# Order of stores and loads in SyncE's queue of a four-layer graph network

## What was changed

The two conditional stores at the end of a step of SyncE's list become one: each step stores the graph two back, if it exists. The two stores behind the loop over the layers stay.

```diff
                     load_res(sp, g)
                     if exists(g.next()) and is_gat(g.next()):
                         flatten_d(sp, g.next())
-                    b, older = g.prev(), g.prev().prev()
-                    if is_gat(g) and is_gat(b) and is_gat(older):
+                    older = g.prev().prev()
+                    if exists(older):
                         store(sp, older)
-                    if exists(b) and (is_att(g) or is_att(b) or is_att(g.next())):
-                        store(sp, b)
```

## What the kernel has to compute

```python
def _L0_gnn_ref(feat_in, adj, W, b, w_src, w_dst, H_w, H_b):
    h = jnp.einsum('bnd,ade->bane', feat_in, W)
    th = jnp.tanh(h)
    attn = einsum(th, w_src) + swapaxes(einsum(th, w_dst), 2, 3)
    attn = softmax(where(~adj, -999.0, leaky(attn, 0.2)), axis=-1)
    feat_out = jnp.einsum('banm,bame->bane', attn, h) + b
    gate = jax.nn.sigmoid(feat_in @ H_w.T + H_b)
    return gate * elu(feat_out) + (1.0 - gate) * feat_in

def _L1_gnn_ref(seq_inputs, Wq, bq, Wk, bk, Wv, bv, Wf, bf, graph_mask):
    scores = jnp.einsum('bhqd,bhkd->bhqk', q, k) / np.sqrt(HEAD_SIZE)
    probs = jax.nn.softmax(scores + bias, axis=-1)
    ctx = jnp.einsum('bhqk,bhkd->bhqd', probs, v)
    return ctx @ Wf + bf

x = _layernorm(x + _L0_gnn_ref(x, adj, ...), axis=-1)
x = _layernorm(x + _L1_gnn_ref(x, ..., adj), axis=-1)
x = _layernorm(x + _L2_gnn_ref(x, adj, ...), axis=-1)
x = _layernorm(x + _L3_gnn_ref(x, adj, ...), axis=-1)
```

## The kernel as it stood

| | before |
|---|---|
| time, median of 3 | 2497.81 us (2494.86 to 2497.95) |
| the profiled execution: its time, its span | 2499.15 us, 2497.3 us |
| TensorE busy | 2337.7 us (94%) |
| VectorE busy | 2038.8 us (82%) |
| ScalarE busy | 1442.8 us (58%) |
| GpSimd busy | 1374.1 us (55%) |
| 560 to 1430 us, nearly all of it the attention layer: TensorE / VectorE / ScalarE busy | 776.92 / 531.50 / 458.52 us of 870 |
| granted TensorE clock there, share of full | 0.97 |

### Profiler output for the unedited kernel

The page is one execution under the profiler, slowest core; times in us unless marked ns, Lnnn a source line. Parts: engine busy times, 40 slices in busy tenths (PEclk is TensorE's granted clock), DMA queues, the critical chain, the costliest instruction groups (busy, mean ns, idle before and its releaser), DMA issues.

```text
span 2497.3 us, 72283 instructions
## 1 busy us (share of the span) xinstructions
PE 2337.7 (94%) x26721; PEld 1830.7 (73%) x26816; DVE 2038.8 (82%) x3661; ACT 1442.8 (58%) x2603; POOL 1374.1 (55%) x1329
## 2 busy tenths in 40 slices
PE   6899999996889999999999889999999999999995
PEld 4677778785667776767776568787878778787874
DVE  4999999996566565666666599999999999999997
ACT  3566666664555555555555456666666666666664
POOL 2576767775232332323232157676776777776776
PEclk9999999998999999999999999999999999999998
DMA  2222222221111111111111122222222222222221
GB/s 62 94 72 72 81 80 73 71 78 47 61 60 41 59 43 57 48 51 60 41 59 42 59 76 74 68 81 80 77 73 73 83 82 73 68 81 81 77 74 56
DMA packets 149888, 167.74 MB, mean 67 GB/s; under 512 B 45222, under 2 KB 149808, under 8 KB 149808
## 3 DMA queue, kind: packets, MB, share of 16 engines
q1 hardware_dynamic: 114992, 158.25, 19.9%
q10 hardware_dynamic: 34816, 8.40, 1.5%
HBM read 115.09 MB, written 50.33 MB: 66 GB/s over the span
## 4 chain that ended last, share of the span: by engine, by line
PE 62%; DMA 4%; ACT 4%; DVE 3%; issue 2%; POOL 1%; SPq 1%; ACTq 0%; DVEq 0%; POOLq 0%
PE ps_o L780 7%; PE ps_b L756 7%; PE ps_h L260 6%; PE ps_h L262 6%; PE ps_h L261 6%; PE ps_t L276 5%; DMA x_in<-x_kept 4%; PE ps_o L771 4%; PE ps_h L858 4%; PE ps_t L716 3%; PE ps_b L913 2%; PE ps_h L254 2%; PE ps_b L903 2%; PE ps_o L925 2%; ACT x_out L318 2%
## 5 line engine op out<-in xcount | busy, mean ns | idle before, releaser
L1396 DVE SCALAR_TENSOR_TENSOR buf_a<-ps_b,mask 128x512 f16<-128x512 f32 x1152 | 766.2, 683 | 46.8 <-PE ps_b L756 39.9
L780 PEld LDWEIGHTS ps_o<-buf_b,buf_a 128*128 128x128 f16 x9216 | 413.3, 97 | 85.5 <-DVE buf_a L1396 3.7
L780 PE MATMUL ps_o<-buf_b,buf_a 128*128 128x66 f16 x9216 | 450.4, 193 | 3.2 <-DVE buf_a L1396 3.2
L260 PE MATMUL ps_h<-w_hi,x_hi 128*128 128x384 f16 x1338 | 439.5, 328 | 9.8 <-DVE x_lo L1369 7.5
L756 PE MATMUL ps_b<-s_parts,pick 128*128 128x256 f16 x2304 | 440.4, 273 | 3.7 <-DVE buf_a L1396 3.5
L262 PE MATMUL ps_h<-w_hi,x_lo 128*128 128x384 f16 x1338 | 439.4, 328 | 0.0
L261 PE MATMUL ps_h<-w_lo,x_hi 128*128 128x384 f16 x1338 | 439.1, 328 | 0.0
L756 PEld LDWEIGHTS ps_b<-s_parts,pick 128*128 128x128 f16 x2304 | 203.2, 98 | 78.9 <-DVE buf_a L1396 4.5
L1100 ACT ACTIVATE x_hi<-ps_t 128x768 f16<-128x768 f32 x128 | 103.7, 810 | 253.0 <-PE ps_t L276 253.0
L1235 ACT ACTIVATE probs<-ps_b,row_max 128x256 f32<-128x256 f32 x384 | 150.6, 481 | 139.1 <-DVE row_max L1492 139.1
L302 POOL TENSOR_TENSOR var_eps<-mean_var,eps_whole 128x2 f32<-128x2 f32 x32 | 7.3, 229 | 405.0 <-DVE mean_var L296 405.0
(11 more groups left out here) (127 smaller groups left out, 5579.8 us busy)
## 6 DMA issues: line engine op xcount, KB each, us to landing
x_kept<-x_out SPq DMA_DIRECT2D x96, 384.0 KB, 2.5
x_in<-x_kept SPq DMA_DIRECT2D x96, 384.0 KB, 3.4
x_res<-x_kept SPq DMA_DIRECT2D x96, 384.0 KB, 3.2
x_in<-in_x SPq DMA_DIRECT2D x32, 384.0 KB, 3.4
x_res<-in_x SPq DMA_DIRECT2D x32, 384.0 KB, 3.2
out_x<-x_out SPq DMA_DIRECT2D x32, 384.0 KB, 2.4
mask<-in_adjT ACTq DMA_DIRECT2D x96, 64.0 KB, 1.9
pick<-s_parts SPq DMA_DIRECT2D x192, 6.0 KB
```

What stands on the lines that cost most here:

```text
L260: nc.tensor.matmul(dst, x_part, w_hi[:, w, k, :], start=(k == 0), stop=False)
L780: last = nc.tensor.matmul(sums[:, t, h % HALF].rearrange("p r e -> p (r e)"), w_att[:, h % NW, m, t * P:(t + 1) * P], vals[g.p][:, r, m, h ...
L1396: nc.vector.scalar_tensor_tensor(w_att[:, h % NW], ps_b[:, h % 2, :].rearrange("p (m n) -> p m n", m=NT), 0.0, mask[:, g.p], op0=ALU.is_lt ...
```

## Timing with the edit

New time over old: 0.9777, so faster.

| | before | after |
|---|---|---|
| time, median of 4 runs each | 2496.34 us (2491.21 to 2497.95) | 2439.84 us (2439.18 to 2440.70) |
| ratio after to before, 95% interval | | 0.9777 (0.9760 to 0.9794) |
| span of the profiled execution | 2497.3 us | 2437.4 us |
| TensorE busy in it | 2337.7 us | 2328.4 us |

The kernel became faster by 56.5 us between the medians; the two profiled spans differ by 59.9 us.

The account below looks back on a forecast made before the run. The prediction took TensorE to bound the attention layer, with waits for x as the removable part: 2497.8 - 49.8 = 2448.0 us, forecast as 2449 us, range 2438 to 2463 us.

Parts of the forecast that it names:

- What bounds the stage: Attention layer: TensorE carries the end; its largest wait is for x, 30 waits, 49.8 us, which goes to zero.
- One step ahead: SyncE's queue, attention layer: the load of x issued at 1011.00 us goes out about one step sooner.
- The gain passes the next wait: Third pair's scores, attention step: moved to about 1015.49 us, 0.9 us after VectorE's subtractions, so the 1.64 us passes through.
- The feared way back: Attention layer and borders: 49.8 us return at another wait, a result buffer is held 7.6 us; about 2505 us, slower 0.02.
- The sum: Whole kernel: 2497.8 us less the 49.8 us of waits for x gives 2448.0 us; forecast 2449.
- The mis-sized term: TensorE's waits for x, attention layer: about 30 steps at 1.66 us, 49.8 us of gain.

## Afterwards

### Why the prediction was right, and where its sum was short

**The main cause.** In the attention layer SyncE's in-order queue had the load of x for a coming step behind a store that waited for ScalarE. In one step of the kernel before ScalarE's result was complete at 1010.03 us, the load went out at 1011.00 us, and TensorE was ready for that x at 1013.23 us, sooner than the transfer could land (3.4 us from issue to landing in the median). TensorE stood still for x in nearly every step: 30 waits, 49.8 us, out of a span of 2497.3 us. With the load of x alone moved ahead of that store, and every store as before, the kernel took 2439.1 us, the same as the changed kernel's 2439.8 us. With the new stores but the load behind them, 36.6 us of those waits came back and it took 2484.4 us. It is the place of the load, and not of the store, that counts.

**What bounds the stage: right.** The forecast held that TensorE carries the end there and that its wait for x is all that the change can remove. After the change TensorE has no wait for x, and an attention step takes about 22.6 us instead of 24.3 (23 steps from 770.25 to 1329.76 us before, 23 from 772.12 to 1291.52 us after).

**One step ahead: right.** The load was forecast to go out about one step sooner. It now goes out 24.4 us ahead of its use, before 3.87 us.

**The gain passes the next wait: right.** The forecast gave the next scores 0.9 us behind VectorE's subtractions. Measured: the subtractions end at 999.53 us (998.12 plus 1.41), the scores begin at 1000.22 us, 0.69 us later and with no wait. The 0.2 us less than forecast are the two costs of a wait that the idle time leaves out (below). The feared way back, a new wait or a held buffer at the layer's borders, did not come: TensorE's longest wait in the layer is the same single 11.6 us as before.

**The sum: too small.** The forecast took the gain to be the idle time that the profile records, 49.8 us. The medians differ by 56.5 us and the profiled spans by 59.9 us: 50.6 us of idle time and 9.3 us of TensorE's busy time (2337.7 to 2328.4 us), for the same 26721 instructions. The forecast of 2449 us was thus 9 us above the measured 2439.8, inside its range of 2438 to 2463. The mis-sized term is the price of a wait. (The 1.66 us that the forecast gave to each of 30 steps is a mean that the one wait of 7.6 us lifts; the other 29 average 1.45 us. The total is not changed by that.)

The part with the waits, between two transposes of x near the two ends of the attention layer (594.79 to 1354.25 us before, 594.35 to 1291.52 us after), became 62.3 us shorter, 12.5 more than the waits. The rest of the kernel behind it took 2.8 us longer than before (1145.9 and 1143.1 us). The granted clock of the last 40 us of the span was 0.78 before and 0.67 after, which fits; it was not tested. Two things are in the 12.5 us:

- *A wait costs more than its idle time.* In the stream without a wait the transposes of x start 0.47 us after the start of the four in front of them (997.54 and 998.01 us). With a wait, as in the step of the kernel before at 1008 to 1017 us, those four are listed as busy for 0.63 us (1012.60 us) and the idle time counts from there: 0.16 us. The next scores then start 2.26 us behind the transposes of x instead of 2.21. The 23 steps of 24.3 and 22.6 us agree: they became 40.1 us shorter, of which 33.7 were idle time and 1.6 one slow stretch, so 4.8 us or 0.2 us a wait are left. For 30 waits that is an estimate of 6 us.
- *The granted clock fell behind some of the waits.* Four stretches in the middle of the layer ran below full clock before and none of them after. First the kernel before (us, busy us of PE, PEld, DVE, ACT and POOL with their instructions, granted clock, share of the DMA engines, GB/s):

```profile
660.00:680.00 20.00, 12.71 (x113) 8.64 (x116) 6.18 (x10) 4.65 (x10) 2.79 (x2) 0.83 0.31 99
700.00:720.00 20.00, 17.48 (x175) 13.19 (x176) 14.49 (x30) 10.65 (x21) 5.58 (x7) 0.91 0.20 65
740.00:760.00 20.00, 17.32 (x173) 12.34 (x174) 10.11 (x17) 7.93 (x17) 3.39 (x3) 0.91 0.21 63
940.00:960.00 20.00, 19.69 (x194) 14.23 (x197) 10.46 (x18) 9.41 (x19) 3.41 (x6) 0.91 0.02 4
```

and the kernel after:

```profile
660.00:680.00 20.00, 19.90 (x218) 15.63 (x217) 12.76 (x25) 12.01 (x25) 5.23 (x7) 1.00 0.18 54
700.00:720.00 20.00, 19.90 (x215) 15.32 (x212) 13.85 (x25) 10.95 (x23) 4.52 (x5) 1.00 0.20 59
740.00:760.00 20.00, 19.75 (x204) 15.04 (x206) 12.83 (x23) 11.85 (x23) 7.51 (x8) 1.00 0.21 62
940.00:960.00 20.00, 19.90 (x230) 15.96 (x229) 13.68 (x25) 12.01 (x25) 7.51 (x8) 1.00 0.20 62
```

The mean clock of a stretch mixes the two levels, 1.2 and 2.4 GHz. What the lower one cost is read from the distance between the transposes of x and the next scores, 2.26 us at full clock: behind three waits for x of 7.6, 2.4 and 2.0 us (transposes at 667.19, 744.64 and 939.95 us) it was 3.90, 3.25 and 3.89 us, together 4.3 us more. The fourth slow stretch began behind a wait of 1.98 us that was not for x (711.00 us) and that is there after the change too, at full clock. About 5 us for all four is an estimate from these.

With the single load behind the longest wait (7.6 us) moved ahead of eight other transfers, that wait fell to 1.24 us, the clock of its stretch rose from 0.83 to 1.00, and the same distance fell from 3.90 to 2.23 us. But in that kernel the other three stretches were at 1.00 as well, behind 29 waits of up to 2.1 us that it kept. So a wait of about 2 us does not always bring the clock down, and which of them does was not found.

The kernel with the new stores and the load behind them shows that the clock is not all. It has 30 waits for x, none of the four stretches was below 1.00, and still TensorE was busy for 2339.8 us, 11.4 more than after the change. Its clock was lower only at the layer's end:

```profile
1340.00:1360.00 20.00, 15.48 (x141) 9.87 (x142) 12.71 (x20) 11.45 (x20) 3.29 (x4) 0.91 0.09 24
1360.00:1380.00 20.00, 16.83 (x121) 10.41 (x120) 6.96 (x15) 5.60 (x12) 0.00 (x0) 0.83 0.01 3
1380.00:1400.00 20.00, 13.43 (x71) 7.20 (x68) 7.55 (x8) 6.03 (x12) 6.02 (x8) 0.69 0.24 78
```

The next 20 us were at 0.97. After the change the same work was at 0.91, 0.89, 0.85 and 1.00 (1300 to 1380 us). The shortfalls are 12.0 and 7.0 us, so the clock can explain at most 5.0 of the 11.4; the other 6.4 fit 0.2 us for each of 30 waits.

The Trainium skill, TensorE: Matmul & The Clock Gate, in "What's actually happening" of Part 1, says that the array's clock is gated to half or full by how busy TensorE has lately been. This trace agrees: behind the 7.6 us wait a 128x384 projection took 0.52 us instead of 0.33. The Trainium skill, DMA: Bandwidth & Descriptors, in "Anatomy of one DMA — SWDGE (gpsimd) path", says that a semaphore wait takes place on the issuing sequencer before the transfer is dispatched. The trace agrees for SyncE's queue: before, the load of x was issued 0.66 or 0.94 us after the store that had waited for ScalarE.

### What to carry to other kernels

In an in-order issue queue, ask of each load what waits stand in front of it, and put a store that waits for the latest result behind the loads of coming steps, or store an older result. A queue that waits for most of its time is no fault in itself; here it still waits 431.9 us for residual buffers, and the kernel with the load of x moved alone, which has next to none of these waits (3.3 us), is no faster. When a wait in a dense stream of matmuls is priced, count its idle time as a lower bound: here the stretch with the waits gave back 62.3 us for 49.8 recorded.

### What was not expected of the hardware

The kernel before scattered far more than the kernels without the waits. Its 17 runs beside the experiments took 2499.6 to 2512.7 us at mean granted clocks of 0.982 down to 0.977; four runs with the load of x moved alone took 2438.4 to 2439.6 us, all at a clock of 0.985. The slowest run had the lowest clock (2512.67 us, 0.977). The kernel with one load moved, which keeps 29 of the waits, scattered too (12 runs, 2484.4 to 2503.6 us, clocks of 0.986 down to 0.979); the one with the new stores and the load behind them, with 30 waits of at most 1.6 us, did so less (four runs, 2482.9 to 2486.8 us, 0.983 to 0.985). So waits of about 2 us in every step seem to leave the clock's level to chance; that is read from the runs' clocks, with unequal numbers of runs, and was not tested by itself.
